# Loops over elements written out, and a setup that starts with the first x

## What was changed

Every hardware loop of the two attention passes becomes a Python loop, so that each engine's program holds all 16 elements in a row. In the setup, x of element 0 is the first transfer, the transfers for the table of relative positions come last, and only what the first norm and the first projection need is made before it. The first stacks are cleared after the first norm, then come the small tables, the relative positions and the second stacks. The centroids are loaded into `o_raw_mla` in place of `hn` and `h2`. Ones in the last 32 rows of `k_stack` are written as 32-bit words. The clearing of `q_parts` moves behind the first attention pass.

```diff
@@ sync
-            sp.dma_start(relx[:, 0:256], rel_t[:, tail:NREL]).then_inc(s_relx, 16)
-            sp.dma_start(relx[:, 256:256 + NREL], rel_t).then_inc(s_relx, 16)
+            load_x(0)
...
+            sp.dma_start(relx[:, 0:256], rel_t[:, tail:NREL]).then_inc(s_relx, 16)
+            sp.dma_start(relx[:, 256:256 + NREL], rel_t).then_inc(s_relx, 16)
             sp.wait_ge(s_vset, 1)
             sp.dma_start(zrow_d.rearrange("a (b c) -> (a b) c", c=P), zero_b[:]).then_inc(s_rel_ld, 16)
-            sp.wait_ge(s_vset, 2)
...
-            sp.wait_ge(s_load, NLOAD)
-            sp.wait_ge(s_vset, 3)
-            sp.wait_ge(s_rel_ld, 208)
+            sp.wait_ge(s_rel_ld, 16)
...
-            load_x(0)
             store_parts(0, "mla")
+            sp.wait_ge(s_vset, 3)
             load_stacks(0, "mla", 0)
+            rel_table()
+            sp.wait_ge(s_vset, 5)
             first_layer(0, True, False)
-            with sp.Fori(1, B - 1) as i:
+            for i in range(1, B - 1):
                 first_layer(i, False, False)
...
-            with sp.Fori(0, B // 2 - 1) as u:
+            for u in range(B // 2 - 1):
                 second_layer(u * 2 + 1, 1, False)
                 second_layer(u * 2 + 2, 0, False)
@@ gpsimd, scalar, vector, tensor: the same two loops written out
@@ scalar
             act.wait_ge(s_load, NLOAD)
-            act.wait_ge(s_vset, 3)
...
+            act.wait_ge(s_vset, 2)
             first_layer(0, True, False)
@@ vector
-            for n in range(2):
-                v.memset(q_stack[n][:], 0.0)
-                v.memset(k_stack[n][0:96], 0.0)
-                v.memset(k_stack[n][96:P], 1.0)
...
+            def clear_stacks(n):
+                v.memset(q_stack[n][:], 0.0)
+                v.memset(k_stack[n][0:96], 0.0)
+                return v.memset(k_stack[n][96:P].bitcast(I32), ONES)
+
             first_norm_a(0)
             first_norm_b(0)
             first_norm_c(0)
             first_norm_d(0)
+            dve.wait_ge(s_const, NCONST)
+            dve.wait_ge(s_load, NLOAD)
...
+            clear_stacks(0).then_inc(s_vset, 1)
...
+            clear_stacks(1).then_inc(s_vset, 1)
+            dve.wait_ge(s_vset, 5)
             first_layer(0, True, False)
-            with dve.Fori(1, B - 1) as i:
+            for i in range(1, B - 1):
                 first_layer(i, False, False)
             first_layer(B - 1, False, True)
...
+            dve.wait_ge(s_rel_sp, 48)
+            v.memset(q_parts[:], 0.0).then_inc(s_vset, 1)
             plan(0)
@@ tensor
             pe.wait_ge(s_const, NCONST)
-            pe.wait_ge(s_vset, 2)
+            pe.wait_ge(s_vset, 1)
             mm(PS[:, 0, 0:1], before[:], ones_b[:, 0:1], start=True, stop=True).then_inc(s_pcol, 1)
             pe.wait_ge(s_load, NLOAD)
-            pe.wait_ge(s_vset, 3)
-            pe.wait_ge(s_rel_ld, 208)
```

More of the change, by code:

```diff
@@ L33, in two_layers @@
     LOW = -1e30
+    ONES = 0x3F803F80
     NREL = dram["rel_emb_t"].shape[1]
@@ L347, in two_layers @@
             (bv0[:], row("L0_attn_bv")), (bv1[:], row("L1_attn_bv")),
-            (hn[:].rearrange("p a b -> p (a b)"),
+            (o_raw["mla"][:, 0, :],
              dram["L1_ffn_centroid"].rearrange("(o e) d -> o (e d)", o=1)[:, 0:4 * D].to_broadcast([P, 4 * D])),
-            (h2[:].rearrange("p a b -> p (a b)"),
+            (o_raw["mla"][:, 1, :],
              dram["L1_ffn_centroid"].rearrange("(o e) d -> o (e d)", o=1)[:, 4 * D:8 * D].to_broadcast([P, 4 * D])),
@@ L398, in _, with load_x @@
             tail = NREL - 256
-            sp.dma_start(relx[:, 0:256], rel_t[:, tail:NREL]).then_inc(s_relx, 16)
-            sp.dma_start(relx[:, 256:256 + NREL], rel_t).then_inc(s_relx, 16)
+            def load_x(e):
+                sp.dma_start(x[:], dram["L0_attn_x"][e].rearrange("(j p) d -> p j d", p=P)).then_inc(s_x, 16)
+            load_x(0)
             with nc.allow_non_contiguous_dma(reason="one row repeated, and short biases"):
@@ L403, in _, with rel_table @@
                     sp.dma_start(dst, src).then_inc(s_load, 16)
+            sp.dma_start(relx[:, 0:256], rel_t[:, tail:NREL]).then_inc(s_relx, 16)
+            sp.dma_start(relx[:, 256:256 + NREL], rel_t).then_inc(s_relx, 16)
             sp.wait_ge(s_vset, 1)
             sp.dma_start(zrow_d.rearrange("a (b c) -> (a b) c", c=P), zero_b[:]).then_inc(s_rel_ld, 16)
-            sp.wait_ge(s_vset, 2)
-            for p in range(3):
-                sp.dma_start(rel_d[p], relp[:, p, :]).then_inc(s_rel_sp, 16)
-            sp.wait_ge(s_rel_sp, 48)
-            for n in range(2):
-                for s, p in enumerate((0, 1, 2, 0, 1, 0)):
-                    sp.dma_start(rel_stack[64 * n + DH * s:64 * n + DH * s + DH, n:2 * T],
-                                 rel_d[p][:, 0:2 * T - n]).then_inc(s_rel_ld, 16)
-            sp.wait_ge(s_load, NLOAD)
-            sp.wait_ge(s_vset, 3)
-            sp.wait_ge(s_rel_ld, 208)
+            sp.wait_ge(s_rel_ld, 16)
+            def rel_table():
+                sp.wait_ge(s_vset, 4)
+                for p in range(3):
+                    sp.dma_start(rel_d[p], relp[:, p, :]).then_inc(s_rel_sp, 16)
+                sp.wait_ge(s_rel_sp, 48)
+                for n in range(2):
+                    for s, p in enumerate((0, 1, 2, 0, 1, 0)):
+                        sp.dma_start(rel_stack[64 * n + DH * s:64 * n + DH * s + DH, n:2 * T],
+                                     rel_d[p][:, 0:2 * T - n]).then_inc(s_rel_ld, 16)
             def store_parts(e, a):
@@ L444, in load_stacks @@
                     sp.dma_start(k_stack[par][0:6 * DH], scr[a, "k"]).then_inc(s_stk[a], 16)
-            def load_x(e):
-                sp.dma_start(x[:], dram["L0_attn_x"][e].rearrange("(j p) d -> p j d", p=P)).then_inc(s_x, 16)
             def store_meta(e, k):
@@ L717, in _ @@
             power_of(0, 1)
+            pool.wait_ge(s_load, NLOAD)
             keep_x(0)
@@ L720, in _ @@
             first_layer(0, True, False)
-            with pool.Fori(1, B - 1) as i:
+            for i in range(1, B - 1):
                 first_layer(i, False, False)
@@ L754, in _ @@
                 pool.wait_ge(s_ys[n], 16 * ROUNDS)
+            pool.wait_ge(s_vset, 6)
             prep(0, 0)
             prep(1, 1)
-            with pool.Fori(0, B // 2 - 1) as u:
+            for u in range(B // 2 - 1):
                 prep(u * 2 + 2, 0)
@@ L875, in _ @@
                 latent_input(0, n)
+            act.wait_ge(s_vset, 2)
             first_layer(0, True, False)
-            with act.Fori(1, B - 1) as i:
+            for i in range(1, B - 1):
                 first_layer(i, False, False)
@@ L941, in _ @@
             second_layer(0, 0, True, False)
-            with act.Fori(0, B // 2 - 1) as u:
+            for u in range(B // 2 - 1):
                 second_layer(u * 2 + 1, 1, False, False)
@@ L978, in _ @@
             link0 = chain(s_link0, 100, 0)
-            v.memset(zero_b[:], 0.0).then_inc(s_vset, 1)
-            v.memset(zero_f[:], 0)
+            v.memset(zero_b[:], 0.0)
             v.memset(ones_b[:], 1.0)
             v.memset(rel_stack[:], 0.0)
-            for n in range(2):
-                v.memset(q_stack[n][:], 0.0)
-                v.memset(k_stack[n][0:96], 0.0)
-                v.memset(k_stack[n][96:P], 1.0)
-            v.memset(crow[:], 0.0)
-            v.memset(negmax[:], 0.0)
@@ L989, in _ @@
[L989 to L1022, removed]
+            v.memset(PS[:, 6:8, :], 0.0).then_inc(s_vset, 1)
             def norm_stats(src, link):
@@ L1288, in _ @@
             first_norm_d(0)
+            dve.wait_ge(s_const, NCONST)
+            dve.wait_ge(s_load, NLOAD)
+            v.tensor_copy(identb[:], ident[:])
+            v.tensor_scalar_mul(bk0s[:], col["L0_attn_bk"][:], SCALE)
+            v.tensor_scalar_mul(bk1s[:], col["L1_attn_bk"][:], SCALE).then_inc(s_vset, 1)
+            dve.wait_ge(s_vset, 2)
+            clear_stacks(0).then_inc(s_vset, 1)
+            dve.wait_ge(s_vset, 3)
+            v.memset(crow[:], 0.0)
+            v.memset(negmax[:], 0.0)
@@ new lines, in _ @@
+            v.memset(zero_f[:], 0)
+            v.memset(vs[0][:], 0.0)
+            link0(v.memset(vs[1][:], 0.0))
+            v.memset(vs[0][:, :, :, DH:DH + 1], 1.0)
+            v.memset(vs[1][:, :, :, DH:DH + 1], 1.0)
+            v.tensor_copy(count[0][:], base_e[:])
+            v.tensor_copy(count[1][:], base_e[:])
+            v.tensor_tensor(upto[:], base_e[:].rearrange("p (e o) -> p e o", o=1).to_broadcast([P, E, E]),
+                            base_e[:].rearrange("p (o e) -> p o e", o=1).to_broadcast([P, E, E]), ALU.is_ge)
@@ new lines, in _ @@
+            link0(v.tensor_tensor(o_raw["mla"][:, 2:4, :], o_raw["mla"][:, 0:2, :], o_raw["mla"][:, 0:2, :], ALU.mult))
+            link0(v.tensor_reduce(cnorm[:].rearrange("p (a e) -> p a e", a=2),
+                                  o_raw["mla"][:, 2:4, :].rearrange("p a (e d) -> p a e d", d=D), AX.X, ALU.add))
```

(20 more changed lines are left out.)

## What the kernel has to compute

```python
x = L0_attn_x                                  # (16, 512, 128): 16 elements of 512 tokens
xn = _layernorm(x, axis=-1)
x = x + _L0_attn_ref(xn, ...) + _L0_ffn_ref(xn, ...)   # window attention, MLA, top-2 of 8 experts
xn = _layernorm(x, axis=-1)
...                                            # the same with relative attention and a second set of experts
# of _L1_attn_ref: 16 heads of 8
qk = einsum('bhld,bhrd->bhlr', q, k) / sqrt(8)
qk = qk + einsum('bhld,lrd->bhlr', q, rel_emb[idx])
out = einsum('bhlr,bhrd->bhld', softmax(qk), v)
# of _L1_ffn_ref
d2 = sum(xs * xs) + sum(centroid * centroid)[None, :] - 2.0 * (xs @ centroid.T)
```

## Baseline

| what | before |
|---|---|
| device time, median of 3 | 5015.34 us |
| the profiled execution | 5013.16 us |
| its span | 5011.3 us |
| busy: PE / PEld / DVE / ACT / POOL | 75% / 60% / 53% / 27% / 26% |
| chain that ended last: PE / DVE / issue / DMA | 50% / 23% / 15% / 5% |
| granted TensorE clock, mean | 0.897 |
| instructions | 148164 |

### One profiled run, no edit

How to read it: one execution, slowest core, us unless ns; L and a number is a source line. 1 busy time by engine, 2 the same in 40 slices (tenths; PEclk the granted TensorE clock), 3 DMA queues, 4 the chain that set the end, 5 groups by cost and what they waited for, 6 DMA issues and landing times.

```text
span 5011.3 us, 148164 instructions
## 1 busy us (share of the span) xinstructions
PE 3768.8 (75%) x64161; PEld 3022.3 (60%) x64161; DVE 2636.5 (53%) x6136; ACT 1350.5 (27%) x1909; POOL 1298.3 (26%) x1400
## 2 busy tenths in 40 slices
PE   1777777777777776857888888888888888889960
PEld 0555455545455554546777777777877777776630
DVE  5555554555555554225566566666666665663322
ACT  0333323332323332322222222222222222223310
POOL 2222222222222222442221222112221222102237
PEclk9898989898999988978998999999999989999985
DMA  2233333333333321533223333332223333303433
GB/s 45 59 71 67 66 66 67 65 70 67 61 63 61 61 59 41 158 113 75 50 53 66 66 66 61 62 62 60 49 47 59 66 66 63 61 20 121 129 107 101
DMA packets 262165, 347.07 MB, mean 69 GB/s; under 512 B 51832, under 2 KB 225880, under 8 KB 256864
## 3 DMA queue, kind: packets, MB, share of 16 engines
q1 hardware_dynamic: 223968, 250.64, 25.0%
q0 software_dynamic: 31424, 85.75, 5.6%
q10 hardware_dynamic: 6144, 1.06, 0.1%
HBM read 185.35 MB, written 150.91 MB: 67 GB/s over the span
## 4 chain that ended last, share of the span: by engine, by line
PE 50%; DVE 23%; issue 15%; DMA 5%; POOL 3%; ACT 3%; ACTq 1%; SPq 1%; DVEq 0%; POOLq 0%
PE ps L1910 5%; PE ps L1879 5%; DVE cm L1383 4%; DVE mcol L1379 4%; PE ps L1875 4%; PE ps L1901 3%; PE ps L1888 3%; PE ps L1894 3%; PE ps L1816 3%; DMA q_stack<-cpart 2%; POOL probs L773 2%; PE ps L1619 2%; PE ps L1576 2%; DVE negmax L1256 2%; PE ps L1999 2%
## 5 line engine op out<-in xcount | busy, mean ns | idle before, releaser
L920 ACT ACTIVATE probs<-ps 128x1024 f32<-128x1024 f32 x512 | 524.7, 1025 | 1565.8 <-PE ps L1901 1554.3
L1879 PE MATMUL ps<-q_stack,rel_stack 128*128 128x32 bf16 x16384 | 829.6, 193 | 67.2 <-issue 67.2
L1879 PEld LDWEIGHTS ps<-q_stack,rel_stack 128*128 128x128 bf16 x16384 | 629.7, 101 | 68.3 <-issue 68.3
L1379 DVE TENSOR_REDUCE mcol<-ps 128x256 f32<-128x1024 f32 x512 | 627.0, 1225 | 62.1 <-PE ps L1879 40.0
L1208 DVE TENSOR_REDUCE negmax<-ps 128x1 f32<-128x384 f32 (+6 forms) x528 | 415.1, 801 | 270.9 <-PE ps L1578 267.1
L1576 PE MATMUL ps<-k_stack,q_stack 128*128 128x128 bf16 (+3 forms) x1024 | 307.2, 358 | 187.2 <-DVE negmax L1208 114.2
L1383 DVE TENSOR_REDUCE cm<-ps 128x2 f32<-128x256 f32 x512 | 216.8, 424 | 418.1 <-PE ps L1888 416.5
L1875 PE MATMUL ps<-k_stack,probs 128*128 128x32 bf16 x8192 | 370.0, 178 | 56.6 <-DMA k_stack<-scr_rel_q 40.1
L832 ACT ACTIVATE probs<-ps 128x512 f32<-128x512 f32 (+2 forms) x512 | 339.1, 701 | 252.7 <-PE ps L1621 250.8
L1875 PE MATMUL ps<-k_stack,o_raw_win 128*128 128x32 bf16 x8192 | 371.4, 178 | 47.5 <-issue 38.6
L1875 PEld LDWEIGHTS ps<-k_stack,probs 128*128 128x128 bf16 x8192 | 333.2, 98 | 81.2 <-issue 64.6
(11 more groups left out here) (309 smaller groups left out, 7014.9 us busy)
## 6 DMA issues: line engine op xcount, KB each, us to landing
yd<-probs SPq DMA_DIRECT2D x78, 256.0 KB, 2.2
scr_mla_q<-q_plain SPq DMA_DIRECT2D x96, 128.0 KB, 2.4
scr_mla_k<-k_parts SPq DMA_DIRECT2D x96, 128.0 KB, 2.4
q_stack<-scr_mla_q SPq DMA_DIRECT2D x16, 768.0 KB
k_stack<-scr_mla_k SPq DMA_DIRECT2D x16, 768.0 KB
scr_win_q<-q_plain SPq DMA_DIRECT2D x96, 128.0 KB, 2.4
scr_win_k<-k_parts SPq DMA_DIRECT2D x96, 128.0 KB, 2.4
q_stack<-scr_win_q SPq DMA_DIRECT2D x16, 768.0 KB
```

The source lines that it names most:

```text
L920: nc.scalar.activation(pr[:, :, :, l:l + LB], PS[:, b:b + 2, :].rearrange("p b (k h l) -> p (b k) h l", k=2, h=H), ACT.Exp).then_inc(s_ex[ ...
L1379: v.tensor_reduce(mcol[:, t % 2], src, AX.X, ALU.max).then_inc(s_rm, 1)
L1879: last = mm(out[:, :, 2 * u:2 * u + 2], rel_stack[:, c:c + P], qe[:, :, l0 + 2 * u:l0 + 2 * u + 2], start=False, stop=True, skip_group_che ...
```

## Measured

Faster: a run takes 1.8% less time than it did.

The changed kernel takes 4931.65 us, the median of 4 runs (4925.41 to 4933.48), where the kernel before took 5018.56 us on the same chip (5011.96 to 5028.63, 4 runs). The ratio is 0.9823 with a 95% interval of 0.9803 to 0.9843, so it is faster by 1.8%, 87 us.

What follows compares the result with a forecast made beforehand. The setup was taken as one serial chain, and the passes as bounded mostly by PE (TensorE), with VectorE next. The sum was 5015 + 1 - 41 - 39 - 12 = 4924 us, range 4890 to 4962.

Steps and rivals of the forecast that it cites:

- The setup: Before the first scores: x asked for first leaves the weights as limit near 18 us; scores start near 66, 41 us less.
- The jumps of the first pass: First attention pass: 13 jumps back each cost an issue gap and slower first matmuls, 3 us each, 39 us in all.
- the step on the written-out bodies: Both attention passes: apart from the jumps, written-out element bodies should run as in the loops; no time counted.
- The second pass: Second attention pass: six jumps back, only 2 us each since a straight-code gap of 3.56 us exists; 12 us in all.
- The clear of `q_parts` ahead of the plan: Behind the first attention pass: the `q_parts` clear, moved ahead of the plan, gives back about 1 us.
- The strongest way to be slower: Written-out elements: PE stalls for issue twice more in each of 28, 200 us, giving about 5120 us; slower had chance 0.03.

## Afterwards

### Why the prediction was right

Forecast were 4924 us, in a range of 4890 to 4962, and 4931.65 us were measured. Two of its steps missed and nearly cancelled: a jump of the first pass cost more than it took, and the bodies of the elements, which it took to run as in the loops, ran slower. That the total came within 8 us of the forecast is in part luck.

The main cause of the 87 us (5018.56 to 4931.65 us) is the end of two kinds of waiting in TensorE's path. The setup gave 41.7 us: the first maximum of the scores came at 67.2 us where it had come at 108.9. The jumps back of TensorE's hardware loops gave most of the rest: the first pass became 35.1 us shorter. The second pass was 11.8 us shorter in the two traces, which no run isolated. Kernels with one part of the change undone show the setup and the first pass. With the new setup and all loops kept, the first maximum was at 67.6 us and the passes took 1769.6 and 2087.1 us, as long as before (1765.3 and 2088.0). With TensorE alone looping in the first pass, that pass took 1771.8 us where it took 1730.2 all written out; with the four other engines looping and TensorE written out, 1737.7. The device times agree: 4982.01 us with all loops kept, 4982.41 with TensorE's in the first pass alone, 4941.84 with the other four engines'.

**The setup: right, 41 us forecast and 41.7 measured.** The step was that x, the norm and the projection are a serial chain behind the clears and the table, that the weights become the next limit near 18 us, and that the chain behind the norm keeps its 48 us. TensorE transposed xn at 18.57 us where it had at 58.80, and the first score came at 65.21 where it had at 106.94, so that chain took 46.6 us for 48.1. The setup has two main moves. With the clears of both stacks put back ahead of the norm, and x still asked for first, the first maximum came at 83.7 us: so x asked for at 0.79 us in place of 51.89, with the 32-bit ones of the clear and the table made later, gave 25.2 us, and moving the clears gave the other 16.5. With x behind the weights instead, and the clears left behind the norm, it came at 74.1 us, in one run.

**The jumps of the first pass: the mechanism right, the price of a jump too small and the gain 4 us too large.** The step took 3 us for each of 13 jumps, 39 us. A jump cost 3.95 us, and the pass became 35.1 us shorter; the next paragraph has the difference. At each jump of the kernel before TensorE stood still for 2.7 to 3.2 us, and its next matmuls ran at a granted clock of 0.50 (1.2 GHz) where they run at 1.00 (2.4 GHz) at a straight border. Two more 16 KB packets went over its instruction queue for each jump: 530 packets with its loop in the first pass, and 504 without it, whether the other engines looped or not, for 13 jumps. TensorE resumed 2.5 to 3.0 us after the start of such a packet. With two elements in a trip, the borders inside a trip had no gap and each of the 6 jumps had one, so it is the jump that costs, and not the arithmetic on the loop's register. These rows fit a fetch of instructions at the jump's target; no run changed the fetch itself. The Trainium skill, page Runtime: NRT & Kernel Launch, section Instruction fetch mechanics, states that engines fetch in blocks of 16 KiB, that the prefetch is purely sequential, and that a taken branch whose target is not in the current window has to wait for a DMA fetch. By that rule a gap comes at the jumps and moves with TensorE's own loop, and the first pass agrees, with its 2.7 to 3.2 us. In the second pass gaps of 2.4 to 9.7 us stand in straight code too, which a taken branch does not explain.

**What the step on the written-out bodies missed.** The prediction held that the written-out bodies run as in the loops. They ran slower. From the start of matmuls, averaged over elements 1 to 13, the border of an element shrank from 3.17 to 0.20 us and the stretch behind it, to the 119th of its 882 matmuls, from 28.59 to 27.61 us, 3.95 us together or 51 us for 13 jumps; the rest of each element grew, and the element as a whole went from 118.62 to 115.81 us, 2.81 us less. So 1.1 us of each element, some 15 us in all, came back inside the bodies. It shows in another way where the first pass looped with two elements in a trip: 6 jumps, each with a gap near 3.1 us, cost 6.2 us in all, and elements without a jump took 114.15 us where written-out ones take 115.8. Most of this stands at one place in the middle of an element, where TensorE waits for a load into `q_stack` (the shift rows, `cpart`). These are the first two matmuls behind that wait, first of element 1 of the changed kernel, then of the same element before:

```profile
233.82 0.58 PE L1628 MATMUL ps<-q_stack,k_stack 128*128 128x512 bf16 x1 [2.66 <-DMA q_stack<-cpart]
234.20 0.31 PE L1630 MATMUL ps<-causal_kq,identb 128*128 128x128 bf16 x1
...
274.15 0.38 PE L1619 MATMUL ps<-q_stack,k_stack 128*128 128x512 bf16 x1 [1.38 <-DMA q_stack<-cpart]
274.37 0.22 PE L1621 MATMUL ps<-causal_kq,identb 128*128 128x128 bf16 x1
```

In the changed kernel the granted clock was 0.50 to 0.52 over the first 8 matmuls there in 9 of elements 1 to 15, and before in 1 of them. Over elements 1 to 13 the wait took 2.47 us on average (before 2.14), and the first 16 matmuls behind it started within 2.35 us (before 1.70): 1.0 of the 1.1 us. With two elements in a trip it was 1.92 and 1.52 us, 1.4 us less than written out, which is most of why its bodies were shorter. Why the wait and the clock differ at this place is not settled.

**The second pass: 12 us forecast and 11.8 between the two traces; the direction is likely, the size not shown.** The step counted 2 us for each of six jumps, since a gap of 3.56 us in straight code showed that issue gaps come without a jump. In the traces the six gaps over 2 us at the jumps sum to 22.3 us and are gone, and those inside the elements rose from 149.3 to 159.9 us; the difference, 11.7 us, matches the gain between these two traces. But six kernels with the same written-out second pass took 2062.4 to 2084.8 us for it, and the two with loops 2087.1 and 2088.0, and all gaps over 2 us in it sum to 155.9 to 170.0 us in the six and to 171.6 and 173.8 in the two. Both comparisons point the same way, but the agreement to 0.2 us is luck. No run undid the loops of this pass alone, and the device times do not show them: 4982.01 us with every loop kept, 4982.41 with TensorE's loop of the first pass alone.

**The clear of `q_parts` ahead of the plan: 1 us forecast; the stretch took 6.3 us more.** The clear itself took 1.34 us in the trace. The rest lies within the scatter: that stretch took 413.2 to 419.7 us in kernels that have the same code in it.

**The strongest way to be slower did not happen.** It was that 16 written-out elements make TensorE stall for issue more often, 200 us more. TensorE's instruction queue carried less (8.95 to 8.26 MB), and the gaps inside the elements of the second pass grew by 10.6 us in all.

### What to carry to other kernels

A jump back costs what the engine loses that sets the pace: here about 3 us of standing still and 1 us of slow clock behind it, on TensorE; the same loops on the four other engines together cost 7.5 us for 13 jumps, though with them the chain has 14% of issue time in place of 8%. So write out, or lengthen the trip, on the pacing engine first, and do not price a change by the share of "issue". Two elements in a trip got all but 6 us of the first pass's gain (10 us by the device times, 4941.9 and 4931.65), with the code of four elements in place of sixteen. And measure the code between the jumps too: here some 15 of 51 us came back inside it. In a setup, ask for the data that starts the longest serial chain first, put on the engines of that chain only what it needs, and let the rest run beside its transfers.

### What the runs showed of the hardware that was not expected

- TensorE also stands still where there is no jump, and waits there for nothing that the profile shows. In the second pass of the changed kernel each of the first 15 elements has one or two gaps of 2.4 to 9.7 us between 104 and 123 us after its start, 8 to 13 us for an element, 159.9 us in all. TensorE resumed each time about 3 us after the start of a 16 KB packet on its instruction queue. That is 3% of the span, and its cause was not tested.
- The stores of the table of relative positions, asked for right behind the first `k_stack` load, stand on the chain with 12.46 us (53.10 to 65.56 us), because SyncE waits for them before it asks for the next x, at 69.66 us. Element 0 took as long as before from first maximum to first maximum (108.3 us in both kernels), so it cost nothing that shows.
- Ones in 32 partitions of `k_stack` took 6.88 us as 8192 bf16 values and 3.47 us as 4096 words of 32 bits.
